# A selective state-space scan regrouped from two token halves to four token quarters

### What does this kernel compute?

```python
dt = softplus(einsum('bsr,dr->bsd', dt_r, dt_proj_w) + dt_proj_b)
A = -exp(A_log)
def step(h, inp):
    dt_t, B_t, C_t, u_t = inp
    dA = exp(dt_t[:, :, None] * A)
    h = h * dA + (dt_t * u_t)[:, :, None] * B_t[:, None, :]
    y = einsum('bdn,bn->bd', h, C_t)
    return (h, y)
y = ys + u * D_param
y = y * silu(z)
x_ssm = einsum('bsd,ed->bse', y, out_proj_w)
return x + gate[:, None, :] * x_ssm
```

### What does the change do?

The stage now goes by four quarters of 512 tokens; both chunks lie side by side in tiles of 1,024, so each step (64 in all) has one bu, one recurrence and one hc. dA is written to PSUM instead of SBUF. In every fourth step bu is computed by GpSimd, from a copy of Pbb that ScalarE makes. bu, hst and hc exist three times; dA, cs and bs twice; Pbb, Pcb and Py once. The skip term becomes the first matmul into Py, with the weights diag(D). The projection writes over Py, and a quarter's end work is done within the first steps of the next. The loops are unrolled.

```diff
+        u_all, zs_all, dt_all, dtu_all = (sb(n, [128, CH, N], f32, keep2) for n in ("u", "zs", "dt", "dtu"))
+        u, zs, dt, dtu = ([t[:, c, :] for c in range(CH)] for t in (u_all, zs_all, dt_all, dtu_all))
+        skip_w = sb("skip_w", [128, CH, 128], f32, keep2)
...
+            for c in range(CH):
+                pool.tensor_scalar(skip_w[:, c, :], ident[:, :], col(f"dp_{c}"), 1.0, ALU.mult, ALU.mult).then_inc(s["skipw"], 1)
...
+        def mamba_scan(u, dt, dtu, u_all, zs_all, dtu_all, bc, sel, acoef, skip_w):
             with ExitStack() as on:
...
+                (s_dtu, s_fresh, s_b, s_c, s_dA, s_bu, s_pbu, s_h, s_ccopy, s_bcopy, s_hc, s_lasthc, s_y, s_ym, s_o, s_x) = (
+                    sem(f"v_{n}", on) for n in "dtu fresh b c dA bu pbu h ccopy bcopy hc lasthc y ym o x".split())
+                WIDE = CH * BANK
+                STEPS = QUARTERS * NS
+                def ring(n, count, width):
+                    return [sb(f"{n}{p}", [128, width], f32, on) for p in range(count)]
+                bu, hst, hc = ring("bu", 3, WIDE), ring("hst", 3, WIDE), ring("hc", 3, WIDE)
+                cs, bs = ring("cs", 2, BANK), ring("bs", 2, BANK)
+                dA = [ps(f"dA{p}", [128, WIDE], f32, on) for p in range(2)]
+                Pbb, Pcb = ps("Pbb", [128, BANK], f32, on), ps("Pcb", [128, BANK], f32, on)
+                Py = ps("Py", [128, WIDE], f32, on)
+                def both(tile):
+                    return tile[:, :].rearrange("p (c t) -> p c t", c=CH)
+                def over_chunks(tile):
+                    return tile[:, :].unsqueeze(1).to_broadcast([128, CH, BANK])
+                def of_quarter(tile, q):
+                    return tile[:, :, q * BANK:(q + 1) * BANK]
+                def on_pool(t):
+                    return t % 4 == 3
+                def inputs(t, pool):
+                    return sum(on_pool(k) == pool for k in range(t + 1))
                 block = on.enter_context(nc.Block())
                 @block.tensor
                 def _(pe):
...
+                    def spread(out_, which, t, signal):
+                        q, n = divmod(t, NS)
+                        pe.matmul(out_[:, :], sel[:, which * NS + n, :], bc[:, q * BANK:(q + 1) * BANK],
+                                  start=True, stop=True).then_inc(signal, 1)
+                    def add_up(t):
+                        pe.wait_ge(s_hc, t + 1) if t < STEPS - 1 else pe.wait_ge(s_lasthc, 1)
                         for c in range(CH):
...
+                            last = pe.matmul(Py[:, c * BANK:(c + 1) * BANK], ident[:, :], hc[t % 3][:, c * BANK:(c + 1) * BANK],
+                                             start=False, stop=True, skip_group_check=True)
+                        last.then_inc(s_y, 1)
+                    def open_sum(q):
+                        if q:
+                            pe.wait_ge(s_x, 2 * q)
+                        for c in range(CH):
+                            pe.matmul(Py[:, c * BANK:(c + 1) * BANK], skip_w[:, c, :], u[c][:, q * BANK:(q + 1) * BANK],
+                                      start=True, stop=True, skip_group_check=True)
+                    def output_projection(q):
+                        pe.wait_ge(s_ym, q + 1)
+                        for c in range(CH):
+                            last = pe.matmul(Py[:, 0:BANK], mat("outp", c, 128), u[c][:, q * BANK:(q + 1) * BANK],
+                                             start=(c == 0), stop=(c == CH - 1), skip_group_check=True)
+                        last.then_inc(s_o, 1)
+                    spread(Pbb, 0, 0, s_b)
+                    spread(Pcb, 1, 0, s_c)
+                    for t in range(STEPS):
+                        q, n = divmod(t, NS)
+                        if t + 1 < STEPS:
+                            if on_pool(t):
+                                pe.wait_ge(s_bcopy, inputs(t, True))
+                            else:
+                                pe.wait_ge(s_bu, inputs(t, False))
+                            spread(Pbb, 0, t + 1, s_b)
+                            pe.wait_ge(s_ccopy, t + 1)
+                            spread(Pcb, 1, t + 1, s_c)
+                        if n == 0 and q:
+                            add_up(t - 1)
+                        elif n == 1 and q:
+                            output_projection(q - 1)
+                        elif n == 2:
+                            open_sum(q)
+                            add_up(t - 2)
+                            add_up(t - 1)
+                        elif n > 2:
+                            add_up(t - 1)
+                    add_up(STEPS - 1)
+                    output_projection(QUARTERS - 1)
                 @block.scalar
                 def _(act):
...
+                    for t in range(STEPS):
+                        q, n = divmod(t, NS)
+                        if t == 2 * NS:
                             act.wait_ge(s_fresh, CH)
+                        if t >= 2:
+                            act.wait_ge(s_h, t - 1)
                         for c in range(CH):
...
+                            act.activation(dA[t % 2][:, c * BANK:(c + 1) * BANK], dt[c][:, q * BANK:(q + 1) * BANK], ACT.Exp,
+                                           scale=acoef[:, c * NS + n:c * NS + n + 1]).then_inc(s_dA, 1)
+                        if t + 1 < STEPS and on_pool(t + 1):
+                            act.wait_ge(s_b, t + 2)
+                            k = inputs(t + 1, True)
+                            if k > 2:
+                                act.wait_ge(s_pbu, k - 2)
+                            act.activation(bs[k % 2][:, :], Pbb[:, :], ACT.Copy).then_inc(s_bcopy, 1)
+                        act.wait_ge(s_c, t + 1)
+                        if t >= 2:
+                            act.wait_ge(s_hc, t - 1)
+                        act.activation(cs[t % 2][:, :], Pcb[:, :], ACT.Copy).then_inc(s_ccopy, 1)
                 @block.vector
                 def _(dve):
...
+                    def input_of(t):
+                        dve.wait_ge(s_b, t + 1)
+                        if t == 2 * NS:
                             dve.wait_ge(s_dtu, CH)
...
+                        if t >= 3:
+                            dve.wait_ge(s_h, t - 2)
+                        dve.tensor_tensor(both(bu[t % 3]), of_quarter(dtu_all, t // NS), over_chunks(Pbb),
+                                          ALU.mult).then_inc(s_bu, 1)
+                    def scan(t):
+                        dve.wait_ge(s_dA, CH * (t + 1))
+                        if on_pool(t):
+                            dve.wait_ge(s_pbu, inputs(t, True))
+                        else:
+                            dve.wait_ge(s_bu, inputs(t, False))
+                        if t >= 3:
+                            dve.wait_ge(s_hc, t - 2)
+                        dve.tensor_tensor_scan(hst[t % 3][:, :], dA[t % 2][:, :], bu[t % 3][:, :], 0.0,
+                                               ALU.mult, ALU.add).then_inc(s_h, 1)
+                    def times_silu_z(q):
+                        dve.wait_ge(s_y, (q + 1) * NS)
+                        dve.tensor_tensor(of_quarter(u_all, q), both(Py), of_quarter(zs_all, q), ALU.mult).then_inc(s_ym, 1)
+                    def into_x(q):
                         dve.wait_ge(s_o, q + 1)
...
+                        for b in (2 * q, 2 * q + 1):
+                            xb = xT[:, b * T:(b + 1) * T]
+                            dve.scalar_tensor_tensor(xb, Py[:, (b % 2) * T:(b % 2 + 1) * T], gate[:, b:b + 1], xb,
+                                                     ALU.mult, ALU.add).then_inc(s_x, 1)
+                    input_of(0)
+                    for t in range(STEPS):
+                        q, n = divmod(t, NS)
+                        if t + 1 < STEPS and not on_pool(t + 1):
+                            input_of(t + 1)
+                        scan(t)
+                        if q and n == 0:
+                            times_silu_z(q - 1)
+                        if q and n == 1:
+                            into_x(q - 1)
+                    t = STEPS - 1
+                    dve.wait_ge(s_h, STEPS)
+                    dve.wait_ge(s_ccopy, STEPS)
+                    dve.tensor_tensor(both(hc[t % 3]), both(hst[t % 3]), over_chunks(cs[t % 2]), ALU.mult).then_inc(s_lasthc, 1)
+                    times_silu_z(QUARTERS - 1)
+                    into_x(QUARTERS - 1)
                 @block.gpsimd
                 def _(pool):
...
+                    for t in range(STEPS - 1):
+                        if on_pool(t + 1):
+                            k = inputs(t + 1, True)
+                            pool.wait_ge(s_bcopy, k)
+                            if t >= 2:
+                                pool.wait_ge(s_h, t - 1)
+                            pool.tensor_tensor(both(bu[(t + 1) % 3]), of_quarter(dtu_all, (t + 1) // NS), over_chunks(bs[k % 2]),
+                                               ALU.mult).then_inc(s_pbu, 1)
```

(89 more changed lines are left out.)

### What does the profiler show before the change?

How to read it: one execution, slowest core, us unless ns; L and a number is a source line. 1 busy time by engine, 2 the same in 40 slices (tenths; PEclk the granted TensorE clock), 3 DMA queues, 4 the chain that set the end, 5 groups by cost and what they waited for, 6 DMA issues and landing times. The chain is left out here.

```text
span 667.1 us, 7136 instructions
## 1 busy us (share of the span) xinstructions
PE 493.0 (74%) x2211; PEld 235.7 (35%) x2211; DVE 514.5 (77%) x543; ACT 310.7 (47%) x381; POOL 280.2 (42%) x174
## 2 busy tenths in 40 slices
PE   4998999887266666555665555568967899999975
PEld 1584585332022222222222222223332354545531
DVE  2563564647999999999999999996577677888713
ACT  3538638865533333333323333320541455566646
POOL 1222023402677777777757777777760000000000
PEclk9998998999588888899788888888985898999988
DMA  3300000000000000000000000000054111222001
GB/s 99 123 0 2 0 1 2 0 0 0 1 0 0 0 0 0 0 0 0 0 0 0 0 0 0 0 1 0 16 134 140 48 36 46 53 53 62 13 1 63
DMA packets 12218, 14.89 MB, mean 22 GB/s; under 512 B 2481, under 2 KB 9505, under 8 KB 12066
## 3 DMA queue, kind: packets, MB, share of 16 engines
q1 hardware_dynamic: 8442, 11.64, 6.1%
q10 hardware_dynamic: 3752, 2.93, 1.5%
HBM read 9.94 MB, written 4.19 MB: 21 GB/s over the span
## 5 line engine op out<-in xcount | busy, mean ns | idle before, releaser
L1025 POOL TENSOR_TENSOR hc<-hst,cs 128x1024 f32<-128x1024 f32 x64 | 208.2, 3272 | 77.5 <-DVE hst L991 56.6
L991 DVE TENSOR_TENSOR_SCAN hst<-dA,bu 128x1024 f32<-128x1024 f32 x64 | 206.8, 3270 | 0.0
L894 PE MATMUL Py<-hc,ident 128*128 128x512 f32 x256 | 138.2, 690 | 4.5 <-POOL hc L1025 4.5
L886 PE MATMUL Pbb<-bc,sel 128*128 128x512 bf16 x64 | 23.6, 458 | 110.1 <-DVE bu L985 102.5
L1450 DVE TENSOR_REDUCE mx<-S 128x2 f32<-128x512 f32 x128 | 84.2, 685 | 25.1 <-PE S L1312 23.3
L954 ACT ACTIVATE dA<-dt,acoef 128x1024 f32<-128x1024 f32 x64 | 73.1, 1147 | 63.9 <-DVE hst L991 60.3
L1431 ACT ACTIVATE E<-S 128x1024 f32<-128x1024 f32 x64 | 65.2, 1023 | 64.5 <-PE S L1380 64.4
L894 PEld LDWEIGHTS Py<-hc,ident 128*128 128x128 f32 x256 | 58.6, 230 | 74.0 <-issue 59.9
L959 ACT ACTIVATE cs<-Pcb 128x1024 f32<-128x1024 f32 x32 | 32.7, 1023 | 108.6 <-POOL hc L1025 87.5
L985 DVE TENSOR_TENSOR bu<-dtu,Pbb 128x1024 f32<-128x1024 f32 x64 | 74.3, 1199 | 1.4 <-PE Pbb L886 1.4
L1312 PE MATMUL S<-kst,qst 67*128 67x256 bf16 x256 | 56.0, 307 | 9.0 <-DMA kst<-k_parts 7.1
(11 more groups left out here) (248 smaller groups left out, 692.6 us busy)
## 6 DMA issues: line engine op xcount, KB each, us to landing
w<-a_w SPq DMA_DIRECT2D x1, 1396.0 KB, 6.0
qst<-q_parts SPq DMA_DIRECT2D x14, 96.0 KB
kst<-k_parts SPq DMA_DIRECT2D x14, 96.0 KB
xT<-a_x SPq DMA_DIRECT2D x2, 512.0 KB, 7.6
out<-xT SPq DMA_DIRECT2D x4, 256.0 KB, 2.0
qst<-q_parts SPq DMA_DIRECT2D x14, 64.0 KB
kst<-k_parts SPq DMA_DIRECT2D x14, 64.0 KB
q_parts<-qpart SPq DMA_DIRECT2D x3, 256.0 KB, 2.3
```

The lines of the kernel that those rows point to most:

```text
L886: last = pe.matmul(out_[:, k:k + BANK], sel[:, bass.ds(n + which * NS, 1), :], bc[:, h * NH + k:h * NH + k + BANK], start=True, stop=True)
L894: last = pe.matmul(Py[c][:, k:k + BANK], ident[:, :], hc[parity][c][:, k:k + BANK], start=opens, stop=True, skip_group_check=True)
L991: dve.tensor_tensor_scan(hst[parity][c][:, :], dA[parity][c][:, :], bu[parity][c][:, :], 0.0, ALU.mult, ALU.add).then_inc(s_h, 1)
L1025: pool.tensor_tensor(hc[parity][c][:, :], hst[parity][c][:, :], cs[parity][:, :], ALU.mult).then_inc(s_hc, 1)
```

### How long did it take before?

| | us |
|---|---|
| time, median of 3 runs (lowest, highest) | 667.49 (665.05, 672.42) |
| span of the profiled execution | 667.1 |
| VectorE busy in the stretch 206 to 320 us of that span | 114.00 of 114.00 |
| TensorE busy in that stretch, mean granted clock | 70.20, 0.90 of full speed |
| GpSimd, ScalarE busy in that stretch | 83.92, 40.98 |
| last recurrence of the stage ends (450.83 + 6.61) | 457.44 |
| last addition to x of the stage ends (469.92 + 0.88) | 470.80 |
| PE busy on Py<-hc,ident over the stage, x256 | 138.2, mean 690 ns |

### What did the forecast say?

VectorE was taken to bound the old scan stage, a two-step loop through TensorE the new: 64 steps 265 us, seams and late dtu 8, tail 9, sum 282 against 294, 12 less; 655 us predicted, range 632 to 682.

### Did it help?

The kernel now needs 0.8% more time.

| | before | changed |
|---|---|---|
| median (lowest, highest) of 21 runs, us | 668.52 (662.7, 678.28) | 678.86 (668.26, 691.2) |
| ratio, 95% interval | | 1.008 (1.0043 to 1.0117) |
| span of the profiled execution, us | 667.1 | 686.3 |
| scan stage in it: first bu to last addition to x, us | 172.26 to 470.80 = 298.5 | 171.86 to 486.63 = 314.8 |

The kernel became 0.8% slower, clear of the noise.

The account below looks back on a forecast made before the run.

Parts of the forecast that it names:

- most of VectorE's gain would be lost to this loop: Scan stage: 3.1 us a step by VectorE alone, but 4.15 expected, since the single Pbb makes a two-step loop.
- the recurrence reading PSUM runs beside GpSimd: Scan stage: with dA in PSUM the recurrence was expected to run beside GpSimd, at about 2.2 us.
- the size of two links on TensorE: In the two-step loop: add_up, the sum, put at 1.8 us (half of eight matmuls) and the spread at 0.3.
- The other links: In the two-step loop: recurrence 2.2 us, hc 2.3, bu 1.2, and handoffs of about 0.5 together.
- the forecast of 8.3: Scan stage: the loop over two steps was to take 8.3 us, 4.15 a step.
- the tail: Term beside the 64 steps: it was to shrink from 13.4 us to about 9.
- the prediction's two sums: Steps plus tail: 265 + 8 + 9 = 282 us after the change, 281 + 13 = 294 before.
- the stage before, put at 294 us: Scan stage of the old kernel: 32 steps of 8.8 us, 281, plus a tail of 13.
- The forecast of 655 us: Whole kernel: 655 us after 12 us less in the scan stage; faster by over 1% given 0.60.
- The rival: TensorE's clock in every add_up: 0.85 us more, 27 us in all, 682 us; slower by over 1% given 0.23.
- the inputs on GpSimd don't shorten the loop: Scan stage: the bu on GpSimd was to leave the loop's length, since GpSimd delays the next hc by as much.

### Why the mechanism was right and the direction wrong

**The main cause.** The change took 78 us of work from VectorE, and gave it back as 92 us of waiting. There is a single tile Pbb for the spread of B, and in TensorE's order the spread for a step stands behind the sum of three steps earlier; VectorE makes each input one step ahead of its recurrence. So recurrence, multiply by C on GpSimd, sum, spread and input form a loop over two steps, 9.43 us long in one cycle of the trace and 9.5 in the mean of the stage. With the sum alone moved one step later, and no other work added or removed, the kernel took 618.8 us instead of 678.86 (0.928 of the time before instead of 1.008), and VectorE's wait for Pbb fell from 93.8 to 20.2 us. That move also raised TensorE's granted clock, from 0.84 and 0.83 in two stretches of the stage to 0.93 and 0.97, so its 8% hold a share of the clock. A run that left the order alone and raised the clock to 0.97 and 0.95 with spare matmuls on TensorE reached 0.984; the 5.6% between the two runs are about what the loop costs at a like clock.

**Right: most of VectorE's gain would be lost to this loop.** The prediction put VectorE's own need at 3.1 us a step and expected 4.15 because of the loop. The loop was there, with the links named. With the sum one step later the shortest cycle of four steps took 13.80 us, 3.45 a step.

**Right: the recurrence reading PSUM runs beside GpSimd.** It took 2.28 us in the mean of 64, beside multiplies of 2.35 us; before, both averaged 3.27 us. With the decay back in SBUF alone they grew to 2.90 and 2.79 us, and the kernel took 715.08 us in its one run. The Trainium skill ("SBUF — State Buffer", section "SBUF: two separate sides") says that VectorE and GpSimd share a port pair as an exclusive lock: a VectorE operation with two SBUF inputs and a GpSimd operation that reads SBUF each hold it for their whole length, and the one that comes second waits. The pair of recurrences that took 5.78 us instead of 4.46 in the run with the decay in SBUF, where 1.45 us of a GpSimd multiply were left when it began, agrees.

**Wrong: the size of two links on TensorE.** The sum was put at 1.8 us and the spread at 0.3, 2.1 together, both at the high clock. In one loop of the trace the sum held TensorE for 294.78 - 291.97 = 2.81 us and the spread led to the input after another 0.67, 3.5 together. The other links came out close to the forecast: recurrence 2.28, multiply by C 2.35, input 1.13, and handoffs of 0.2 instead of 0.5. That is 9.43 instead of 8.3 us, or 4.7 instead of 4.15 a step. The very next loop, whose sum took 1.98 us, was 8.19 us long: at the high clock the forecast of 8.3 holds, and the step that failed is to have priced every loop so. The stage's mean of 9.5 us for two steps shows that most loops were not so cheap; the stage grew by 16 us in the profiled pair instead of shrinking by 12. The kernel before gave a warning: its 64 sums of this size kept TensorE busy for 138.2 us, 2.16 each, and the 1.8 came from one of its cheap rows. The remaining terms matter less: the tail took 9.6 us (9 forecast), and the 2 to 3 us between the first input and the first recurrence stand in neither of the prediction's two sums (the stage before, put at 294 us, measured 298.5).

**Why these links were long: the granted clock.** It has two levels, 1.2 and 2.4 GHz, and the loop makes TensorE wait for GpSimd once in every two steps. Of the 18 sums of four matmuls behind the longest such waits (2.2 to 3.6 us), 16 took 2.8 to 3.7 us and two 1.98; where TensorE had just worked, most took 1.9. The mean clock of the stage hardly fell (0.84 and 0.83 in two stretches, against 0.86 and 0.88 in the same stretches before). What changed is where the dear sums stand: before, VectorE was busy without a break (206.8 and 74.3 us in its two main groups, with 1.4 us of waiting), so they cost it next to nothing; now VectorE's next input waits for them. With the gap filled by eight spare spreads in two of four steps the clock rose to 0.97 and 0.95, the sums kept TensorE busy for 132.6 us instead of 157.7, and the kernel took 660.04 us. The forecast of 655 us is 0.981 of the time that it started from; the result is 1.008 and this run 0.984, so the fill brings back 2.4 of the 2.7% (1.2 to 3.6 by the ends of the two intervals), some 16 us. What the rest is was not isolated; dear sums remain in that run too. The Trainium skill ("TensorE: Matmul & The Clock Gate", section "What's actually happening") calls the throttled state the default, from which activity releases the engine; the run with the gap filled agrees, in that more matmuls made it faster.

**The rival named this, and its total is near by luck in part.** The way to the slower side was said to be the clock: 0.85 us more for the sum in each loop, 27 us in all, 682 us; the median was 678.86. That price is half of what a row of eight matmuls took beyond another (5.29 against 3.60 us), which lies between the costs at the two levels. A sum of four cost up to 1.7 us more (3.68 against 1.98), but not in every loop: of the 54 sums that stand alone in the trace, 24 took over 2.5 us. Fewer and dearer came out alike. The mistake was to count this as the unlikely case: before, the slow sums already stood in the rows, behind a wait of 4.33 us, and the new loop has waits of 2.2 to 3.6 us in it.

**GpSimd's share.** That the inputs on GpSimd don't shorten the loop held: with all of them on VectorE the kernel took 674.88 us, and the 19 us of added work went into VectorE's wait, which fell from 93.8 to 66.9 us.

### What carries over to other kernels?

When an engine's work shrinks, write down the loop through the other engines that its next input goes through, in the order in which each engine's queue holds it, and divide by the steps that it spans; a single buffer refilled behind a slow operation can cost as much as was saved. Here moving one operation by one place in a queue was worth 8% of the time (0.928 instead of 1.008 of before), the higher clock that came with it included. Whether a second buffer for the spread of B would have done as much was not tested. Price TensorE inside such a loop at the clock that it will have behind the loop's own waits.

### What was not expected of the hardware?

Spare matmuls made the kernel faster: TensorE was given 8 x 2 spreads per four steps that no result uses, and the time fell from 678.86 to 660.04 us. And the handoffs were shorter than thought: 0.14 us from the end of VectorE's recurrence to the start of GpSimd's multiply (287.15 + 2.28 to 289.57), and 0.05 us from there to the first matmul (289.57 + 2.35 to 291.97), where 0.5 us had been put in for all of the loop's.
